# Other steps for the second layer's groups of experts

**Profile.** One profiled execution on the slowest core, in us unless ns is written; L12 is line 12 of the kernel. 1 busy time (PEld: TensorE's weight loads), 2 busy tenths in 40 slices (PEclk: granted clock), 3 DMA queues, 4 the chain that ended last, 5 costly groups with the idle time before them and its releaser, 6 DMA issues.

```text
span 585.3 us, 15087 instructions
## 1 busy us (share of the span) xinstructions
PE 432.6 (74%) x6350; PEld 309.2 (53%) x6350; DVE 391.9 (67%) x934; ACT 209.7 (36%) x247; POOL 138.5 (24%) x161
## 2 busy tenths in 40 slices
PE   3756856976878766857769579488998687988736
PEld 1625755754656433524445356365687556875524
DVE  5678973787656878798784878884558444454256
ACT  2324322756447624341232331035311252108113
POOL 4113034422210020403222120222222422103622
PEclk9666987988797957675576775788798889879758
DMA  8763097545561052140621400643335333230102
GB/s 248 214 170 137 18 248 204 164 117 155 163 161 51 11 130 59 32 113 26 176 59 32 110 21 18 183 114 101 101 117 162 136 101 101 73 88 21 45 11 85
DMA packets 46935, 62.61 MB, mean 107 GB/s; under 512 B 9266, under 2 KB 38578, under 8 KB 46610
## 3 DMA queue, kind: packets, MB, share of 16 engines
q1 hardware_dynamic: 38612, 33.26, 20.4%
q0 software_dynamic: 8256, 28.40, 16.3%
HBM read 39.15 MB, written 6.55 MB: 78 GB/s over the span
## 4 chain that ended last, share of the span: by engine, by line
PE 48%; DVE 30%; issue 8%; ACT 8%; another core or an unknown queue 4%; POOL 1%; DMA 1%; SPq 0%; ACTq 0%; DVEq 0%
PE ps_turn L399 9%; PE ps_turn L387 5%; DVE tsum L1228 4%; DVE gm L1225 3%; PE ps_score L749 3%; PE ps_proj L792 3%; PE ps_score L810 3%; PE ps_proj L821 3%; PE ps_proj L679 2%; DVE turned L1278 2%; PE ps_score L775 2%; ACT pT L959 2%; PE ps_proj L688 2%; DVE left L314 1%
## 5 line engine op out<-in xcount | busy, mean ns | idle before, releaser
L959 ACT ACTIVATE pT<-ps_score 128x1024 f32<-128x1024 f32 x64 | 65.4, 1023 | 146.1 <-PE ps_score L775 60.7
L399 PE MATMUL ps_turn<-wblock,xn 128*128 128x128 f32 x368 | 57.8, 322 | 10.9 <-ACT xn L413 10.2
L399 PEld LDWEIGHTS ps_turn<-wblock,xn 128*128 128x128 f32 x368 | 55.1, 237 | 12.9 <-ACT xn L413 11.7
L364 POOL DMA_DIRECT2D wblock<-in_L_we x38 | 21.8, 574 | 167.1 <-issue 167.1
L356 POOL DMA_INDIRECT xg<-rows,token_of x46 | 45.7, 993 | 61.7 <-DVE token_of L1161 44.9
L950 ACT ACTIVATE pT<-ps_score 128x1024 f32<-128x1024 f32 x32 | 32.7, 1022 | 76.3 <-PE ps_score L623 71.5
L1329 DVE TENSOR_REDUCE gm<-ps_score 128x16 f32<-128x1024 f32 x32 | 39.0, 1218 | 25.8 <-PE ps_score L749 23.0
L1225 DVE TENSOR_REDUCE gm<-ps_score 128x8 f32<-128x1024 f32 x32 | 39.0, 1218 | 20.3 <-ACT pT L950 17.0
L387 PE MATMUL ps_turn<-xgT,wblock 128*128 128x128 f32 x368 | 48.5, 287 | 3.5 <-issue 3.5
L387 PEld LDWEIGHTS ps_turn<-xgT,wblock 128*128 128x128 f32 x368 | 45.5, 200 | 5.5 <-issue 5.2
L1535 POOL DMA_INDIRECT moe<-sorted_y,pos x32 | 31.4, 980 | 49.0 <-DMA sorted_y<-ys 29.3
(11 more groups left out here) (280 smaller groups left out, 871.4 us busy)
## 6 DMA issues: line engine op xcount, KB each, us to landing
wblock<-in_L_we POOLq DMA_DIRECT2D x38, 578.0 KB
wblock<-in_L_we SPq DMA_DIRECT2D x8, 578.0 KB, 4.4
qT<-xs SPq DMA_DIRECT2D x24, 128.0 KB, 2.5
q2raw<-xn SPq DMA_DIRECT2D x24, 128.0 KB
sorted_y<-ys SPq DMA_DIRECT2D x22, 128.0 KB, 1.8
eq<-xs SPq DMA_DIRECT2D x18, 128.0 KB, 2.4
ek<-xl SPq DMA_DIRECT2D x18, 128.0 KB
rows<-xn SPq DMA_DIRECT2D x8, 256.0 KB
```

What stands on the lines that cost most here:

```text
L399: ins = te.matmul(EX[:, n * P:(n + 1) * P], hT[:, n, c * P:(c + 1) * P], w2[:, 2 * (g % 2) + n, c * D:(c + 1) * D], start=(c == 0), stop=( ...
L959: nc.scalar.activation(pT[:, n % 2, :], SLOT[PLACE["p2", L, b, u]], ACT.Exp).then_inc(s.p, 1)
```

**Starting point.**

- median of 3 runs: 586.0 us (585.7 to 592.31)
- the profiled execution: 586.97 us, its span 585.3 us
- TensorE busy: 432.6 us (74%), granted clock 0.781 on average
- VectorE busy: 391.9 us (67%)
- ScalarE busy: 209.7 us (36%)
- GpSimd busy: 138.5 us (24%)
- DMA: 62.61 MB, mean 107 GB/s
- chain that ended last: TensorE 48%, VectorE 30%, ScalarE 8%, issue 8%
- products with w2 (line 399), both layers: 57.8 us of TensorE, 368 matmuls
- products with w1 (line 387), both layers: 48.5 us, 368 matmuls

**Task.**

```python
# layer 1, attention branch (layernorm, 16 heads of 8, blended windows of 64) and the MLP behind it
ctx = windowed_attention(q, k, v, WIN)
out = ctx @ wproj + bproj + hidden_states
h = gelu(layernorm(out, ln2_g, ln2_b) @ w1 + b1, approximate=False)      # 128 -> 512
s = h @ w2 + b2 + out                                                   # 512 -> 128

# layer 1, experts: the best of 8 for each token
top_idx = argmax(xn @ gate_w.T + gate_b + expert_bias)
for e in range(8):
    y = relu(xn @ w1[e] + b1[e]) @ w2[e] + b2[e]                        # 128 -> 512 -> 128
    g += (top_idx == e) * y
x = x + s * silu(g)
```

**Change tried.** The second line of `GROUP_AT` lists the steps of layer 1's 12 groups. The first two stay; the third to the last each move by one or two steps, so that the last stands in step 9.4 instead of 9.2. Nothing else is changed.

```diff
 GROUP_AT = [at(1, 4), at(1, 6), at(1, 8), at(1, 10), at(2, 1), at(2, 3), at(2, 5), at(2, 7), at(2, 9), at(3, 0), at(3, 2), at(3, 4),
-            at(7, 2), at(7, 4), at(7, 6), at(7, 8), at(7, 10), at(8, 1), at(8, 3), at(8, 5), at(8, 7), at(8, 9), at(9, 0), at(9, 2)]
+            at(7, 2), at(7, 4), at(7, 7), at(7, 9), at(8, 0), at(8, 2), at(8, 4), at(8, 7), at(8, 9), at(9, 0), at(9, 2), at(9, 4)]
 GROUP = {s: g for g, s in enumerate(GROUP_AT)}
```

**Outcome.** Run time went up by 2.1%.

The changed kernel takes 596.67 us (median of 10 runs, 593.45 to 599.3) beside 586.03 us of the kernel before (median of 10, 579.37 to 594.48): a ratio of 1.0209, 95% interval 1.0163 to 1.0255. Ratios are taken over fast executions alone, without those in the chip's slower state, so this one is not the quotient of the two medians (1.018). The kernel is slower by about 2%; whether by a little more or less than that the interval leaves open.

The account below looks back on a forecast made before the run. The prediction took TensorE to set the pace in periods 7 to 9, with short waits for VectorE and ScalarE. Its terms, -3.9 - 2.7 + 4.05 + 2.9 = +0.35 us, gave 586 us, with 579 to 592 us 8 times in 10.

Parts of the forecast that it names:

- the premise of the sum: Whole change: every TensorE product stays in place and only groups of experts move between steps; no size of its own.
- Period 7 and step 7.8: Period 7 loses a group, -3.9 us; step 7.8's down products wait 2.35 us and run slower, +4.05 us.
- The start of period 8: A group in step 8.0, ahead of the headT projection, covers TensorE's 2.74 us wait for VectorE: 2.7 us less.
- Period 9: Three groups instead of two bring 3.9 us back; 1 us falls into waits for ScalarE, so 2.9 us more.
- the +0.35 us: Whole kernel: sum of the terms for periods 7 to 9, expected to be indistinguishable from zero.
- The way to a slower kernel: Steps 6 of periods 7 and 8: TensorE waits for ScalarE, clock drops, last store delays gathers; about 598 us.

**Why the prediction was wrong.**

The prediction was 586 us with 579 to 592 us; the kernel took 596.67 us.

**The main cause: two loads of expert weights became late.** GpSimd issues them, in program order. In step 2 of each of periods 7 to 9 the MLP's bias addition stands ahead of the load, and it waits for rows that VectorE writes a step later. The new list puts groups into steps 8.0 and 9.0, whose successors' loads meet that addition, with the next group only two short steps away. TensorE then stood idle for 5.12 and 4.49 us ahead of w1 products, 9.6 us where the kernel before has 1.5 us of such waits; the medians differ by 10.6 us. Putting the load ahead of the addition, and nothing else, brought the changed kernel to 587.38 us, from 1.0209 to 1.0026 of the kernel before; the same edit in the kernel before gave 1.0013. The Trainium skill ("TensorE: Matmul & The Clock Gate", in the section "Architectural detail: the array is 16× 32×32, not 1× 128×128") says that the queue of GpSimd is a strict FIFO for each of its Q7 cores. The order in the trace agrees: the load's issue at 460.72 us follows the addition of 459.51 us, although its place had been free since 452.17 us; in the run with the addition put behind the load it was issued at 455.77 us.

**The step that failed** is the premise of the sum, that the change "leaves every product in place; it only moves groups of experts between steps". I priced TensorE's products and its waits for VectorE and ScalarE, and took the weights' loads to move along with the groups. They do, but they move within GpSimd's program as well, to another side of an instruction that waits. The trace of the kernel before could have shown it. Its addition starts after a wait of 2.90 us for VectorE, in the very step (8.2) where a load would now stand, and its w1 products of step 8.3 already waited:

```profile
456.19 2.02 PE L387 MATMUL ps_turn<-xgT,wblock 128*128 128x128 f32 x16 [1.53 <-issue]
457.06 1.27 POOL L1566 TENSOR_TENSOR s_out<-s_out,third 128x512 f32<-128x512 f32 x1 [2.90 <-DVE sqq L1388]
```

**Period 7 and step 7.8** (one group less, -3.9 us, given back by a wait for the transposed maxima and slower down products, +4.05 us): the shape came as told. From the first w1 products of step 7.2 to the output projection of step 8.0 it took 54.2 us where it had been 53.5 us. The down products waited 2.01 us and took 5.44 us, where 2.35 and 5.44 us were forecast.

**The start of period 8** (a group in step 8.0 covers the 2.74 us wait for headT): it was covered, 0.49 and 0.19 us were left, but a new wait of 1.4 us for VectorE's biases took a part back. With both loads on time the stretch from step 7.2 to the maxima of step 8.8 was 4.7 us shorter, where the terms for it (-3.9, +4.05 and -2.7 us) add up to -2.55 us.

**Period 9** (one group more, +2.9 us, with 1 us of it covered by waits for ScalarE) was sized too small. With both loads on time the stretch from step 8.8 to 9.8 took 53.2 us at a granted clock of 0.84, and 50.0 us at 0.90 in a kernel whose period 8 alone differs. The kernel before takes 46.3 us there at 0.89, and 48.4 us at 0.82 with the same groups and the load first. At like clocks the group costs 3.7 to 4.8 us, so I see no cover. The errors of this term and of the first stretch are opposite, 1 to 2 us each. So it is partly luck that the moved steps alone cost as little as the +0.35 us I had added up.

**The way to a slower kernel** that I named (TensorE waiting for ScalarE beside the MLP's up products, a lower clock after each new wait, the last store holding back the gathers) came to 598 us. That is near the measured time by luck, as the causes were others. ScalarE's exp held the MLP's up products for 2.6 us where it had been 3.0 us, and the first gather still waited for TensorE's weighing and not for the last store. Only its part on the clock has some truth: the 16 w1 products behind the 5.12 us wait took 3.51 us at a granted clock of 0.56, where they take 2.05 us at 1.00.

**Open** is how much the late load of period 9 costs where period 8's groups stand in steps 8.1, 8.3 and 8.5 and the other moves are kept. That kernel took 597.5 us (1.0206), although only one late load was left, and 594.35 us (1.0189) with the load ahead of the addition. Its traces show that these steps give up the 4.4 us that groups in 8.0, 8.2 and 8.4 save up to the maxima of step 8.8, so the moved group is paid in full. By these traces the second kernel should lose about 5 us; it lost about 11 (1.0189), and for the rest I have no cause. Its profiled execution was 5 us slower than the first kernel's up to the maxima, at a granted clock of 0.80 against 0.86. So the late loads are shown as the cause of this change's loss, and not as the cause in every list that moves a group from period 7 to 9.

**What to carry to other kernels.**

When work is moved between steps of a software pipeline, follow every engine's program and not only the busy one: an engine that is 24% busy can hold the busiest one up, if its cheap instruction (here the issue of a load) lands behind one that waits. Keep issues of loads ahead of arithmetic that waits for others in the same step. A delay costs only what exceeds the time until the data is needed, so compare it with the shortest distance between two groups and not with the mean one: a hold-up of nearly 6 us cost no wait where the next group's products stood 15.5 us away (the kernel before already had one, of 6.1 us), and one of 8.5 us cost 5.1 us where the rows were ready after 7.8 us.

**What the runs showed of the hardware.**

The load's row on GpSimd is 0.63 us long, but the product that needed its 578 KB began 4.34 us after the issue, and 6.9 us after the first of two issues for a group of two tiles. The Trainium skill ("Perfetto Trace Analysis", section "Per-instruction lifecycle: what the profiler-reported window actually captures") says that for DMAs the whole data movement lies outside the reported window; the trace agrees. The profile names no releaser for the two waits ("issue"). That the loads ended them is shown by the run in which GpSimd issued the loads ahead of the addition: there they were 0.24 and 0.41 us. A wait for gathered rows in another run does name its DMA.

TensorE's granted clock differs between traces more than I had thought: two kernels with the same TensorE program in period 8, and two gathers placed otherwise on GpSimd, ran the same stretch of it at 0.70 and 0.89, 34.1 against 30.0 us. Whether the gathers had a part in it no run shows. Differences of under 1% between single traces say little, and a wait that is gone from the trace can be hidden in one execution's time.
